# Low-rank FFN as one loop over token groups, and projection pieces gathered at the unit ends of the attention

## What was changed

The FFN becomes one loop of 128 steps. U1 for the first 512 tokens stands ahead of it; U1 for each later group, V2 for each earlier group, and the last five transposes of the LayerNorm are placed in fixed steps of the loop (FFN_AUX). U2 runs two steps behind V1 instead of one, Hs has four buffers instead of two, and the accumulator of U2 alternates between pR and pG. VectorE takes over the evictions of U1 (but the first) and of QT. The bias b2 is no longer added by one-row matmuls: GpSimd adds it, broadcast, to the residual. U1, V1, U2 and V2 are laid out on the host as they lie in SBUF. In the attention, the step at offset 3 of each unit (the first step in which TensorE needs pY after the copy) counts four times when the pieces are shared out.

```diff
@@ def qkv_fill():
     for p in range(NPAIR - 1):
         lo, hi = U_FIRST[4 * p], U_LAST[4 * p + 3] + 1
         pieces = [(p + 1, kind, b, k) for kind, b in QKV_UNITS for k in range(4)]
+        ends = [U_FIRST[4 * p + qc] + 3 for qc in range(4)]
+        shares = [i for i in range(lo, hi - 2) for _ in range(4 if i in ends else 1)]
         for n, piece in enumerate(pieces):
-            table[lo + int((hi - lo - 2) * n / len(pieces))].append(piece)
+            table[shares[n * len(shares) // len(pieces)]].append(piece)
     return table
+def ffn_aux():
+    units = [("u1", tc + 1, rc) for tc in range(3) for rc in range(2)]
+    table = [[] for _ in range(128)]
+    for n in range(5):
+        table[2 + 2 * n].append(("tr", NT - 5 + n, 0, 0))
+    order = []
+    for tc in range(4):
+        if tc >= 1:
+            for n in range(8):
+                table[32 * tc + 5 + 2 * n].append(("v2", 4 * (tc - 1) + n // 2, n % 2, 3))
+                order.append(("v2", 4 * (tc - 1) + n // 2, n % 2))
+        if tc < 3:
+            for n in range(8):
+                table[32 * tc + 21 + n].append(("u1", tc + 1, n // 4, n % 4))
+                if n % 4 == 0:
+                    order.append(("u1", tc + 1, n // 4))
+    for n in range(8):
+        order.append(("v2", 12 + n // 2, n % 2))
+    return table, {u: k for k, u in enumerate(order)}
...
@@ def pool_attention(pool):
-            pool.dma_start(out=bufs["ffn_V1"][:],
-                           in_=W["V1"].rearrange("(a p) f -> p a f", p=128)).then_inc(f_ld, 16)
...
+            pool.dma_start(out=U1[:], in_=W["U1"]).then_inc(f_ld, 16)
+            pool.dma_start(out=V1[:], in_=W["V1"]).then_inc(f_ld, 16)
+            pool.dma_start(out=U2[:], in_=W["U2"]).then_inc(f_ld, 16)
+            pool.dma_start(out=V2[:], in_=W["V2"]).then_inc(f_ld, 16)
...
@@ def pe_wo(pe):
-            for i in range(NT - 5, NT):
-                pe_transpose_ln(pe, 3, i, ln_tm3)
...
+        def pe_ffn_aux(pe, kind, a, b, k):
+            if kind == "tr":
+                pe_transpose_ln(pe, 3, a, ln_tm3)
+                return
+            n = AUXI[(kind, a, b)]
+            ps = pring[n % 2]
+            if kind == "v2" or k == 0:
+                if n >= 2:
+                    pe.wait_ge(x_ev, n - 1)
+                else:
+                    pe.wait_ge(l_te[3], NT)
+            if kind == "u1":
+                for dt in (2 * k, 2 * k + 1):
+                    ins = pe.matmul(ps[:, :], U1[:, dt, b * 128:(b + 1) * 128],
+                                    lnT[:, dt, a * 512:(a + 1) * 512],
+                                    start=(dt == 0), stop=(dt == 7))
+            else:
+                pe.wait_ge(u2_ev, a // 4 + 1)
+                for rt in range(2):
+                    ins = pe.matmul(ps[:, :], QT[:, rt, a * 128:(a + 1) * 128],
+                                    V2[:, rt, b * 512:(b + 1) * 512],
+                                    start=(rt == 0), stop=(rt == 1))
+            if k == 3:
+                ins.then_inc(x_mm, 1)
+
+        def dve_ffn_aux(dve, kind, a, b):
+            n = AUXI[(kind, a, b)]
+            dve.wait_ge(x_mm, n + 1)
+            if kind == "u1":
+                dve.tensor_copy(PT[:, b, a * 512:(a + 1) * 512],
+                                pring[n % 2][:, :]).then_inc(x_ev, 1)
+            else:
+                dve.wait_ge(b2_add, a + 1)
+                sl = slice(b * 512, (b + 1) * 512)
+                dve.tensor_tensor(xres[:, a, sl], pring[n % 2][:, :], xres[:, a, sl],
+                                  ALU.add).then_inc(x_ev, 1)
+
+        def pe_ffn(pe):
+            pe.wait_ge(f_ld, 64)
+            pe.wait_ge(w_res, NT - 1)
+            for rc in range(2):
+                for dt in range(ND):
+                    ins = pe.matmul(pG[:, rc * 512:(rc + 1) * 512],
+                                    U1[:, dt, rc * 128:(rc + 1) * 128], lnT[:, dt, 0:512],
+                                    start=(dt == 0), stop=(dt == ND - 1))
+            ins.then_inc(u1_mm, 1)
+            pe.wait_ge(w_res, NT)
+            pe.wait_ge(u1_ev, 1)
+            for j in range(130):
+                if j < 128:
+                    tc, fs = divmod(j, 32)
+                    if j >= 2:
+                        pe.wait_ge(v1_ge, j - 1)
+                    if fs == 0 and tc >= 1:
+                        pe.wait_ge(x_ev, AUXI[("u1", tc, 1)] + 1)
+                    for rt in range(2):
+                        ins = pe.matmul(pY[:, (j % 2) * 512:(j % 2) * 512 + 512],
+                                        V1[:, rt, fs * 128:(fs + 1) * 128],
+                                        PT[:, rt, tc * 512:(tc + 1) * 512],
+                                        start=(rt == 0), stop=(rt == 1))
+                    ins.then_inc(v1_mm, 1)
+                    for unit in FFN_AUX[j]:
+                        pe_ffn_aux(pe, *unit)
+                if j >= 2:
+                    tc, fs = divmod(j - 2, 32)
+                    pe.wait_ge(v1_ge, j - 1)
+                    if fs == 0 and tc >= 2:
+                        pe.wait_ge(u2_ev, tc - 1)
+                    for rc in range(2):
+                        ins = pe.matmul(qacc[tc % 2][:, rc * 512:(rc + 1) * 512],
+                                        U2[:, fs, rc * 128:(rc + 1) * 128],
+                                        Hs[:, (j - 2) % 4, :],
+                                        start=(fs == 0), stop=(fs == 31))
+                    ins.then_inc(u2_mm, 1)
+            for n in range(8):
+                pe_ffn_aux(pe, "v2", 12 + n // 2, n % 2, 3)
+
+        def act_ffn(act):
+            act.wait_ge(u1_mm, 1)
+            act.activation(PT[:, :, 0:512], pG[:, :].rearrange("p (a b) -> p a b", a=2),
+                           AF.Identity).then_inc(u1_ev, 1)
+            for j in range(128):
+                fs = j % 32
+                act.wait_ge(v1_mm, j + 1)
+                if j >= 4:
+                    act.wait_ge(u2_mm, j - 3)
+                act.activation(Hs[:, j % 4, :], pY[:, (j % 2) * 512:(j % 2) * 512 + 512],
+                               AF.Gelu_apprx_tanh, bias=b1[:, fs:fs + 1]).then_inc(v1_ge, 1)
+                for unit in FFN_AUX[j]:
+                    if unit[0] == "tr":
+                        act_evac_ln(act, 3, unit[1])
+
+        def dve_ffn(dve):
+            for j in range(130):
+                if j < 128:
+                    for kind, a, b, k in FFN_AUX[j]:
+                        if kind != "tr" and k == 3:
+                            dve_ffn_aux(dve, kind, a, b)
+                if j >= 2 and (j - 2) % 32 == 31:
+                    tc = (j - 2) // 32
+                    dve.wait_ge(u2_mm, j - 1)
+                    dve.tensor_copy(QT[:, :, tc * 512:(tc + 1) * 512],
+                                    qacc[tc % 2][:, :].rearrange("p (a b) -> p a b", a=2)
+                                    ).then_inc(u2_ev, 1)
+            for n in range(8):
+                dve_ffn_aux(dve, "v2", 12 + n // 2, n % 2)
+
+        def pool_ffn(pool):
+            pool.wait_ge(b2_ld, 16)
+            for tt in range(NT):
+                pool.wait_ge(l_nm[3], tt + 1)
+                pool.tensor_tensor(xres[:, tt, :], xres[:, tt, :], b2_b[:],
+                                   ALU.add).then_inc(b2_add, 1)
...
```

More of the change, by code:

```diff
@@ L46, in host_constants @@
     c["hselT"] = np.ascontiguousarray(c["hsel"].T)
-    c["ones_col"] = np.ones((1, 128), dtype=BF)
     dist = np.abs((np.arange(TW)[None, :] - 1920) - np.arange(128)[:, None])
@@ L62 @@
     "hselT": ([16, 128], F32),
-    "ones_col": ([1, 128], BF16),
     "toep": ([8, 128, 2, TW], BF16),
 }
-EARLY = ("ident", "identf", "tri", "hblk", "dsel", "hsel", "hselT", "ones_col")
+EARLY = ("ident", "identf", "tri", "hblk", "dsel", "hsel", "hselT")
 WEIGHT_SPECS = {
@@ L82, with __init__ @@
     "bout": [1, 1024],
-    "U1": [1024, 256],
-    "V1": [256, 4096],
+    "U1": [128, 8, 256],
+    "V1": [128, 2, 4096],
     "b1": [128, 32],
-    "U2": [4096, 256],
-    "V2": [256, 1024],
+    "U2": [128, 32, 256],
+    "V2": [128, 2, 1024],
     "b2": [1, 1024],
 }
[L92 to L108, removed]
 class Prog:
     ARENA_BYTES = 207 * KB
-    def __init__(self, nc, stack):
+    def __init__(self, nc):
         self.nc = nc
-        self.stack = stack
-        self.names = {}
-        self.stage = ""
         arena = nc.alloc_sbuf_tensor("arena", [128, self.ARENA_BYTES], mybir.dt.uint8)
         self.base = nc.lookup_mloc(arena).addr
[L124 to L130, removed]
     def sb_at(self, name, shape, dtype, off):
@@ L151, in __call__ @@
         return h
[L154 to L296, removed]
@@ L421, in qkv_fill @@
         pieces = [(p + 1, kind, b, k) for kind, b in QKV_UNITS for k in range(4)]
+        ends = [U_FIRST[4 * p + qc] + 3 for qc in range(4)]
+        shares = [i for i in range(lo, hi - 2) for _ in range(4 if i in ends else 1)]
         for n, piece in enumerate(pieces):
```

(94 more changed lines are left out.)

## The computation

```python
def _L1_attn_ref(x, Wqkv, bqkv, Wout, bout):
    qkv = (x @ Wqkv + bqkv).reshape(B, L, 3, n_heads, head_dim)
    q, k, v = (qkv[:, :, 0], qkv[:, :, 1], qkv[:, :, 2])
    scores = jnp.einsum('bqhd,bkhd->bhqk', q, k) / math.sqrt(head_dim)
    scores = scores + slopes[None, :, None, None] * bias[None, None]
    probs = jax.nn.softmax(scores, axis=-1)
    out = jnp.einsum('bhqk,bkhd->bqhd', probs, v).reshape(B, L, D)
    return out @ Wout + bout

def _L1_ffn_ref(x, U1, V1, b1, U2, V2, b2):      # D_MODEL, D_FF, RANK = 1024, 4096, 256
    P = jnp.einsum('bsd,dr->bsr', x, U1)
    H = jax.nn.gelu(jnp.einsum('bsr,rf->bsf', P, V1) + b1)
    Q = jnp.einsum('bsf,fr->bsr', H, U2)
    return jnp.einsum('bsr,rd->bsd', Q, V2) + b2

x = x + _L1_attn_ref(_layernorm(x, axis=-1), ...)
x = x + _L1_ffn_ref(_layernorm(x, axis=-1), ...)
```

## Where the time went without the edit

| | us |
|---|---|
| median of 3 runs | 2790.93 (2790.61 to 2807.47) |
| profiled execution | 2790.39 |
| its span, slowest core (core 5) | 2788.8 |
| spans of the 8 cores | 2757.5 to 2788.8 |
| mean granted TensorE clock of core 5 | 0.971 of full |
| TensorE matmul busy | 2606.3 (93%) |
| VectorE busy | 1597.2 (57%) |
| ScalarE busy | 873.1 (31%) |

### One profiled run, no edit

The page is one execution under the profiler, slowest core; times in us unless marked ns, Lnnn a source line. Parts: engine busy times, 40 slices in busy tenths (PEclk is TensorE's granted clock), DMA queues, the critical chain, the costliest instruction groups (busy, mean ns, idle before and its releaser), DMA issues.

```text
span 2788.8 us, 37872 instructions; the slowest of 8 cores (2757.5 to 2788.8 us)
## 1 busy us (share of the span) xinstructions
PE 2606.3 (93%) x13414; PEld 1109.5 (40%) x13414; DVE 1597.2 (57%) x2037; ACT 873.1 (31%) x1073; POOL 226.3 (8%) x253
## 2 busy tenths in 40 slices
PE   2899988999999999999999999989899999888999
PEld 1455544444444444444444444443222222224331
DVE  5455556673745547365563745777677777768002
ACT  2455551201000000000000000026677777752660
POOL 0000000000000000000000000021111111113000
PEclk9999998999999999999999999999999999999995
DMA  6111143581845828275481836331222211126002
GB/s 170 16 20 20 20 65 121 92 153 31 153 86 99 143 42 152 49 137 105 80 154 33 153 66 120 54 127 24 57 57 53 57 53 46 27 55 113 1 1 121
DMA packets 55061, 218.12 MB, mean 78 GB/s; under 512 B 15634, under 2 KB 20898, under 8 KB 36706
## 3 DMA queue, kind: packets, MB, share of 16 engines
q0 software_dynamic: 29344, 156.30, 32.8%
q1 hardware_dynamic: 24818, 59.31, 6.4%
q10 hardware_dynamic: 720, 0.09, 0.0%
HBM read 359.12 MB, written 12.85 MB: 133 GB/s over the span
## 4 chain that ended last, share of the span: by engine, by line
PE 79%; DVE 8%; issue 4%; ACT 3%; DVEq 3%; DMA 3%; SPq 0%; ACTq 0%
PE pY L1116 11%; PE pG L1116 11%; PE pR L1116 11%; PE pY L1097 5%; PE pR L1097 5%; PE pG L1097 5%; PE pR L642 4%; PE pS L1336 3%; PE pY L1394 3%; PE pT L1336 3%; PE pY L1396 3%; PE pR L648 2%; ACT eS L1405 2%; PE pR L1377 2%; PE pY L231 2%
## 5 line engine op out<-in xcount | busy, mean ns | idle before, releaser
L1426 DVE TENSOR_TENSOR eS<-eS,toep 128x1024 bf16<-128x1024 bf16 x456 | 353.2, 787 | 140.5 <-ACT eS L1405 139.5
L1116 PE MATMUL pY<-wout,win 128*128 128x512 bf16 x1368 | 324.8, 380 | 2.8 <-DVE xres L1070 2.8
L1116 PE MATMUL pG<-wout,win 128*128 128x512 bf16 x1368 | 324.5, 380 | 0.0
L1116 PE MATMUL pR<-wout,win 128*128 128x512 bf16 x1360 | 321.3, 379 | 0.0
L1405 ACT ACTIVATE eS<-pR 128x1024 bf16<-128x1024 f32 x228 | 234.7, 1029 | 85.8 <-PE pR L1377 85.6
L1405 ACT ACTIVATE eS<-pG 128x1024 bf16<-128x1024 f32 x228 | 234.8, 1030 | 61.2 <-PE pG L1377 60.6
L1394 PE MATMUL pY<-eS,vt 128*65 128x512 bf16 x456 | 177.8, 390 | 46.9 <-DVE stB L1440 37.1
L1219 DVE TENSOR_TENSOR wacc<-pR,wacc 128x1024 f32<-128x1024 f32 x128 | 156.7, 1224 | 90.4 <-PE pR L1116 90.1
L1219 DVE TENSOR_TENSOR wacc<-pG,wacc 128x1024 f32<-128x1024 f32 x128 | 156.7, 1224 | 89.1 <-PE pG L1116 88.8
L1219 DVE TENSOR_TENSOR wacc<-pY,wacc 128x1024 f32<-128x1024 f32 x128 | 156.7, 1224 | 80.7 <-PE pY L1116 80.5
L1116 PEld LDWEIGHTS pY<-wout,win 128*128 128x128 bf16 x1368 | 134.1, 98 | 164.9 <-issue 4.8
(11 more groups left out here) (232 smaller groups left out, 3262.2 us busy)
## 6 DMA issues: line engine op xcount, KB each, us to landing
win<-w_in POOLq DMA_DIRECT2D x64, 1024.0 KB, 10.1
wout<-w_outT POOLq DMA_DIRECT2D x64, 1024.0 KB, 14.5
toep<-toep SPq DMA_DIRECT2D x8, 1984.0 KB, 9.2
xs<-x SPq DMA_DIRECT2D x16, 512.0 KB, 4.7
xres<-x SPq DMA_DIRECT2D x4, 2048.0 KB, 20.6
invb<-inv SPq DMA_DIRECT2D x64, 128.0 KB, 2.9
out<-xres SPq DMA_DIRECT2D x16, 512.0 KB, 2.6
ipw<-ipw POOLq DMA_DIRECT2D x24, 256.0 KB, 3.8
```

Source lines behind the costliest of these rows:

```text
L1116: ins = pe.matmul(acc[n % 3][:, nh * 512:(nh + 1) * 512], win[c % 3][:, a, dt * 128:(dt + 1) * 128], wout[c % 3][:, a, nh * 512:(nh + 1) * ...
L1426: dve.tensor_tensor(es, es, toep[:, p % 2, :, off:off + 512], ALU.mult).then_inc(sc_al, 1)
```

## On the chip

Run time went down by 2.8%.

The kernel after takes 2710.02 us (median of 4 runs, 2708.67 to 2727.57) where the kernel before takes 2790.77 in the same runs; the ratio is 0.9724, 95% interval 0.9694 to 0.9755. Some runs of a kernel take 2 to 15% longer, with the cores of one die at a lower clock; medians here are over all runs, ratios over the others alone. The profiled execution took 2710.25 us, the span of its slowest core (core 5 again) is 2708.7 us, and the spans of the eight cores are 2693.9 to 2708.7 us, at clocks of 0.983 to 0.986. Busy time of core 5: TensorE 2551.4 us (94%), VectorE 1612.6 (60%), ScalarE 859.8 (32%).

The account below looks back on a forecast made before the run. TensorE was taken to bound both changed places, losing time to waits or low clock. FFN 77 us less (2712 instead of 2788.8), attention about 27 less, 5 kept back: 2692 us, 8 times in 10 between 2672 and 2716.

Parts of the forecast that it names:

- the two places: The FFN's last projection with its gelu loop, and the attention: TensorE bounds both and loses time to waits or low clock.
- the mechanisms of V2 and of the loop: FFN: 64 bias matmuls dropped, 48 of 64 others moved into the loop; deeper skew cuts steps from 1.035 to 0.86 us.
- the term for the attention: Attention: three more pieces of 0.43 us at 28 unit ends cover most of each 1.2 us pY wait, about 27 us less.
- the sum: FFN: loop starts near 2565.5, ends near 2702, then copy, half tiles and store: 2712 instead of 2788.8, 77 us less.
- its strongest way to be wrong: V2: the 0.51 clock is not the one-row matmuls' doing and meets the merged loop; about 2828 us; slower had chance 0.02.
- U2's second step of skew: Gelu loop: U2 two steps behind with four Hs buffers should close the gap from 1.035 to 0.86 us a step.
- The chain: Ahead of the loop: tile 14 added at 2560.4, projection 3.5, eviction 1.2, so loop starts near 2565.5 instead of 2589.2.
- the 5 held back: Whole kernel: 5 us of the forecast gain kept back for imperfect overlap.

## Looking back

### Why the prediction was right, and which of its terms were not

The forecast was 2692 us (2672 to 2716) and 96% for faster; the kernel took 2710.0 against 2790.8. The direction and the two places held, and so did the mechanisms of V2 and of the loop; the term for the attention was 27 us where 18 came, and one stage was missing from the sum. The main cause of the gain is the last projection of the FFN, V2. In the slowest core 68.6 us lay between the last gelu and the end, and 13.9 do after the change. The larger part of that is not overlap but the loss of 64 one-row bias matmuls: with these alone left out of the kernel before, it took 2754.7 us instead of 2790.3, and the 68.6 became 30.9. With everything changed but all of V2 kept behind the loop, the kernel took 2717.2 us, only 7 us more than with the full change. The rest of the gain is the start of the loop, 21.6 us earlier after the output projection because only the first group's U1 stands ahead of it, and about 18 us in the attention; 7.3 us were lost in the output projection, and the loop, which now holds the other work, is 6.3 us longer. What the new layout of the weights on the host gives by itself was not measured.

**V2 at half clock.** The prediction read a granted clock of 0.51 over 64 us from the profile and named, as its strongest way to be wrong, that this was not the one-row matmuls' doing. A run with full-height matmuls in their place settles it: as many matmuls, 2762.1 us, and V2's clock back at 1.00 after eight of them. What the one-row matmuls did was to keep the clock at a half once it had fallen. It fell right behind the 1.4 us pause ahead of V2, and not in every core: in 5 of the 8 cores of the kernel before, which then took 68 to 69 us from the last gelu to the end, while the other 3 took 41.5. It also fell in 4 of 8 cores with full-height matmuls and in 2 of 8 with none in their place, and came back in all six. So the one-row matmuls are not needed for the fall; that the pause is its cause is likely, but no run took the pause away. As the slowest core is the metric, the kernel before paid the 27 us between the two. The remaining 10.6 (41.5 to 30.9) are what leaving the small matmuls out saves at full clock. The Trainium skill, "TensorE: Matmul & The Clock Gate", section "What's actually happening", says that the throttled clock is the default and that sustained activity of the engine releases it. By that rule V2 should have got its clock back, since TensorE was busy for 61.4 of 62 us. The traces agree for full-height matmuls only; with the one-row ones between, the clock stayed at 0.50, in all eight cores in which it had fallen (of 16, in two kernels). The busy share of the profile did not tell which it would be.

**The loop.** The forecast of 136.5 us for 608 matmuls of 0.216 us and five transposed tiles was nearly met: 138.8 from the first V1 matmul (2557.45) to the QT copy (2696.26), with TensorE busy for 135.8 of the 136.9 us from the first gelu on. The forecast also let U2's second step of skew, with four Hs buffers, bring a step from 1.035 us down to 0.86. Over the steps that hold nothing extra it took 0.89, and 0.86 from the fifth step on. With U2 one step behind and the four buffers kept, these steps took 1.00 us and the loop 142.6 us instead of 135.3, so about 7 us hang on the skew.

**The start of the loop.** The forecast let it start 2 us after the last residual of the output projection; the first V1 matmul came 4.2 us after it. The chain forgot ScalarE's list: the eviction of the first U1 result stands in it behind the last LayerNorm root, which waits for VectorE's statistics, and behind the copy of a transposed tile (1.01 us). The timeline of the kernel after (start us, us):

```profile
2550.30 3.61 PE L1468 MATMUL pG<-lnT,U 128*128 128x512 bf16 x16 [1.10 <-DVE xres L1398]
...
2555.27 0.20 ACT L454 ACTIVATE sd<-ve 128x2 f32<-128x2 f32 x1 [5.93 <-DVE ve L448]
2555.38 1.01 ACT L478 ACTIVATE lnT<-pT 128x1024 bf16<-128x1024 bf16 x1
...
2556.29 1.02 ACT L1505 ACTIVATE PT<-pG 128x1024 bf16<-128x1024 f32 x1
...
2557.45 1.02 PE L1482 MATMUL pY<-PT,V 128*128 128x512 bf16 x4 [3.54 <-ACT PT L1505]
2558.12 1.28 ACT L1512 ACT_TABLE_LOAD   x1 [0.82 <-PE pY L1482]
```

U1 was done at 2553.9, and its eviction started at 2556.3. Then gelu's table load, 1.28 us, stood ahead of the first gelu.

**A stage that was not in the sum.** The forecast took the output projection as unchanged. It grew from 69.1 to 76.4 us, because GpSimd now adds b2 to the residual while VectorE normalises. VectorE's 128x1024 normalisation takes 0.81 us alone, up to 2.84 us beside such an addition, and the chain that ends the stage runs through VectorE (its residual additions, statistics and the waits for normalisations). With the additions held back until the stage was over, the kernel took 2703.1 us and the stage 70.4. The Trainium skill, "SBUF — State Buffer", section "Who interferes with whom", says that VectorE's `tensor_scalar` may enter a mode that needs the port pair shared with GpSimd, and that whoever is first holds the pair for the whole instruction. The trace agrees: each normalisation that started inside an addition ended 0.54 to 0.55 us after it, and those that started first took 0.81 us. Two of them took 5.37 us beside two additions of 5.10 together, and 1.53 us ahead of the next.

**The attention.** The forecast was 27 us, by three more pieces of projection work at each of 28 unit ends; the attention alone was worth about 18 (2772.5 against 2790.3 us with only that part changed). The sharing has 74 shares for 56 pieces in a pair of 64 steps, so an end with four shares holds three pieces, and it had about one before. By the instruction tables, the full pieces at 27 of the ends (all but the first) went from 28 to 83: 55 moved, not the 81 of three for each. Over the first seven pairs of heads in core 5, without the first four steps, these ends took 72.9 us instead of 66.2, and all other steps 430.0 instead of 453.9: 17.2 us less. So each piece moved took 0.43 us from elsewhere, and about 0.12 of it came back. Half of what came back (3.4 of 6.7 us) did so at seven ends that now hold four or five pieces, more than the wait hid; the first end, which got four more, took 2.0 us longer. At four of the ends two of the three pieces are transposes, which take about 0.1 us and fill little.

**The tail.** For the copy of QT, the last eight half tiles of V2 and the store behind the loop 10.2 us were forecast and 12.4 measured: the half tiles took 1.07 us each at first and 0.86 later, not 0.75, 8.2 us in all instead of 6. TensorE waits here for VectorE's addition and VectorE for the next matmuls in turn. In this short tail the clock was 0.75 on average; the four cores in which it fell early took 13.9 to 14.0 us from the last gelu to the end and the other four 13.1, so the clock accounts for some 0.8 us.

In sum: 9.5 us too much up to the end of the attention, 7.3 missing for the output projection, 2.2 for the loop's start, 2.3 for the loop, 2.2 for the tail, less the 5 held back. That is 18.5 us, and 18 lie between 2692 and 2710. All five errors go the same way, so none hid another; the 5 us held back hid part of them. The 17.5 us gained up to the end of the attention in core 5 are in part chance: 2.5 of them lie ahead of its first attention step, in work that the change does not touch, and 15.0 in the attention. The mean of the eight cores there is 17.6 us.

### What to carry to other kernels

Read the granted clock of every stage and of every core, not of the slowest alone: equal instructions at two speeds in two cores of one run show that the clock had fallen in one of them (61.4 and 34.3 us for the same 128 matmuls). Be wary of one-row matmuls (a bias by way of a ones vector) in a stage behind a pause; here they cost more in clock (27 us) than in work (10.6). When work is moved to an idle engine, ask what it shares with the engine that paces the stage. When units are weighted for sharing, count what an end really gets, and what it had before.

### What the runs showed of the hardware that was not expected

- One-row matmuls let TensorE stay at half clock: 0.50 over 62 us at 99% busy; with full-height matmuls in their place the clock was back at 1.00 after eight. When the clock had not fallen behind the pause, the same stream ran at 1.00 throughout (38 us in core 6). In these three cores they did not pull it down; in the eight where it had fallen they did not raise it.
- The fall is a matter of the core: 5 of 8 cores in one execution of the kernel before, 3 of 8 with only the attention changed, and 4 and 2 of 8 with full-height matmuls and with none in place of the one-row ones. What decides it was not tried.
- A 128x1024 normalisation on VectorE took 0.81 us alone or when it started first, and up to 2.84 us when it started inside a GpSimd addition, then ending 0.54 to 0.55 us after that addition. GpSimd's addition took 2.34 to 2.36 us alone and 2.79 to 2.81 when it started while a normalisation ran. VectorE's additions from PSUM (1.22 us) were not slowed.
